# Decoder block: the mean term of the last normalisation moves into the residual, and the last stage is reordered

## The diff under test

The mean term leaves VectorE. GpSimd forms `fnmr`, the negated mean times the reciprocal deviation, multiplies `w_sum` by it for two blocks at a time (`shift`), and adds that to the residual, in place. VectorE's output is then one operation a block, sums times deviation plus residual, straight from PSUM. The last store is two halves, `squared` becomes bfloat16, and the four engines' orders are new.

```diff
             def write_out(c):
-                sp.wait_ge(out_added, 2 * c + 2)
-                sp.dma_start(out_v[c], xo[:]).then_inc(out_written, 16)
+                if c < END:
+                    sp.wait_ge(out_added, 2 * c + 2)
+                    sp.dma_start(out_v[c], xo[:]).then_inc(out_written, 16)
+                else:
+                    for i in range(2):
+                        sp.wait_ge(out_added, 2 * c + i + 1)
+                        sp.dma_start(out_v[c, :, 2 * i:2 * i + 2, :], xo[:, 2 * i:2 * i + 2, :]).then_inc(out_written, 16)
...
+            def residual(c):
...
+                pool.wait_ge(frstd_ready, BLK * (c + 1))
+                pool.tensor_tensor(fnmr[:], nmean[:], frstd[:, c % 2, :], ALU.mult).then_inc(nmr_done, 1)
+                pool.wait_ge(nmr_done, 3 * c + 1)
+                pool.wait_ge(x2_kept, c + 1)
+                for i in range(2):
+                    rows = slice(2 * i, 2 * i + 2)
+                    if c or i:
+                        pool.wait_ge(kept_done, 2 * c + i)
+                    pool.tensor_tensor(shift[:], w_sum[:, None, :].broadcast_to([P, 2, E]), fnmr[:, rows, None].broadcast_to([P, 2, E]),
+                                       ALU.mult).then_inc(nmr_done, 1)
+                    pool.wait_ge(nmr_done, 3 * c + i + 2)
+                    pool.tensor_tensor(x2_f[:, c % 2, rows, :], x2_f[:, c % 2, rows, :], shift[:], ALU.add).then_inc(kept_done, 1)
...
-            def f_centre(c):
+            def f_out(c):
                 dve.wait_ge(fp_done, HT * (c + 1))
-                dve.wait_ge(means_ready, BLK * (c + 1))
+                dve.wait_ge(kept_done, 2 * c + 2)
                 if c:
                     dve.wait_ge(out_written, 16 * c)
                 for blk in range(BLK):
-                    i = dve.scalar_tensor_tensor(out=xo[:, blk, :], in0=w_sum[:], scalar=nmean[:, c % 2, blk:blk + 1],
-                                                 in1=ps[:, 6 + blk // 2, (blk % 2) * E:(blk % 2 + 1) * E],
+                    i = dve.scalar_tensor_tensor(out=xo[:, blk, :], in0=ps[:, 6 + blk // 2, (blk % 2) * E:(blk % 2 + 1) * E],
+                                                 scalar=frstd[:, c % 2, blk:blk + 1], in1=x2_f[:, c % 2, blk, :],
                                                  op0=ALU.mult, op1=ALU.add)
-                i.then_inc(f_centred, 1)
-
-            def f_out(c):
-                if not 0 <= c < NCH:
-                    return
-                dve.wait_ge(f_centred, c + 1)
-                dve.wait_ge(frstd_ready, BLK * (c + 1))
-                dve.wait_ge(x2_kept, c + 1)
-                for blk in range(BLK):
-                    i = dve.scalar_tensor_tensor(out=xo[:, blk, :], in0=xo[:, blk, :], scalar=frstd[:, c % 2, blk:blk + 1],
-                                                 in1=x2_f[:, c % 2, blk, :], op0=ALU.mult, op1=ALU.add)
-                i.then_inc(out_added, 2)
+                    if blk % 2:
+                        i.then_inc(out_added, 1)
```

The orders, cut to what moves furthest. GpSimd: `residual(c - 2)` stands after `rstd_2(c + 1)`, before `probabilities(c, 4)`; `x1_plus_b` and `rstd_3` move from the end of a turn to the beginning of the next, `x2_plus_b` to its second half. VectorE: `f_out(c - 2)` stands where `f_centre(c - 2)` stood. ScalarE: squares of block 0 go into the turn before. TensorE:

```diff
             for c in range(-2, NCH):
-                q2(c, 1)
+                f_transpose(c - 2, 0)
                 f_transpose(c - 2, 1)
                 o2(c - 1, 0)
                 o2(c - 1, 1)
...
+                x_scores(c, 2)
+                if c == 1:
+                    prepare(4)
                 x_pT(c, 0)
-                x_scores(c, 2)
...
                     out_proj(c + 1, 1)
+                if c == 0:
+                    prepare(3)
...
                 x_values(c, 1)
-                f_transpose(c - 1, 0)
-                if c == -1:
-                    prepare(3)
-                if c == 0:
-                    prepare(4)
+                q2(c + 1, 1)
```

and ScalarE at the end of the kernel:

```diff
             gelu(END, 1)
             ft_high(END - 1, 7)
+            squares(END, 0)
             gelu(END, 2)
             gelu(END, 3)
             ft_high(END, 0)
+            squares(END, 1)
             ft_high(END, 1)
+            squares(END, 2)
             ft_high(END, 2)
+            squares(END, 3)
             ft_high(END, 3)
-            squares(END, 0)
             ft_high(END, 4)
-            squares(END, 1)
             ft_high(END, 5)
-            squares(END, 2)
             ft_high(END, 6)
-            squares(END, 3)
             ft_high(END, 7)
```

More of the change, by code:

```diff
@@ L61 @@
 ABS_EPS = 1e-6
-RING_PHASE = (("q2", 1, 0), ("o2", 0, -1), ("o2", 1, -1), ("pt", 0, 0), ("s", 4, 0), ("s", 5, 0), ("out", 0, 1), ("out", 1, 1),
[3 rows of a table removed]
+RING_PHASE = (("o2", 0, -1), ("o2", 1, -1), ("s", 4, 0), ("s", 5, 0), ("pt", 0, 0), ("out", 0, 1), ("out", 1, 1), ("pt", 1, 0),
[3 rows of a table added]
 NARROW = ()
@@ L256, in build @@
         o2T = sb("o2T", [P, KT, CH])
-        squared = sb("squared", [P, F])
+        squared = sb("squared", [P, F], BF16)
         gsum = sb("gsum", [P, BLK])
-        nmean = sb("nmean", [P, 2, BLK])
+        nmean = sb("nmean", [P, BLK])
+        fnmr = sb("fnmr", [P, BLK])
+        shift = sb("shift", [P, 2, E])
         gvar = sb("gvar", [P, BLK])
@@ L354, in build @@
         frstd_ready = sem("frstd_ready")
-        f_centred = sem("f_centred")
+        nmr_done = sem("nmr_done")
+        kept_done = sem("kept_done")
         hT_done = sem("hT_done")
@@ L507, in _ @@
                 write_out(c)
-            sp.wait_ge(out_written, 16 * NCH)
+            sp.wait_ge(out_written, 16 * (NCH + 1))
         @block.gpsimd
@@ L568, in x1_plus_b @@
                 pool.wait_ge(x1_added, 2 * c + 2)
+                if c == 0:
+                    pool.wait_ge(pv_done, GROUPS * UNITS)
                 if c:
@@ L623, in means_f @@
                 pool.wait_ge(gelu_done, BLK * c + blk + 1)
-                if c >= 2:
-                    pool.wait_ge(f_centred, c - 1)
-                pool.tensor_tensor(nmean[:, c % 2, blk:blk + 1], gsum[:, blk:blk + 1], mean_of[:], ALU.mult).then_inc(means_ready, 1)
+                pool.tensor_tensor(nmean[:, blk:blk + 1], gsum[:, blk:blk + 1], mean_of[:], ALU.mult).then_inc(means_ready, 1)
             def rstd_f(c, blk):
@@ L637, in rstd_f @@
                 pool.tensor_tensor(frstd[:, k, blk:blk + 1], fveps[:, blk:blk + 1], mhalf[:, 0:1], ALU.pow).then_inc(frstd_ready, 1)
+            def residual(c):
+                if not 0 <= c < NCH:
+                    return
+                pool.wait_ge(frstd_ready, BLK * (c + 1))
[10 more added lines that the diff above has]
+                    pool.tensor_tensor(x2_f[:, c % 2, rows, :], x2_f[:, c % 2, rows, :], shift[:], ALU.add).then_inc(kept_done, 1)
             pool.wait_ge(c_weights, C_LOADS)
@@ L642, in _ @@
             for c in range(-2, NCH):
-                if c == 0:
-                    pool.wait_ge(pv_done, GROUPS * UNITS)
+                rstd_f(c - 2, 1)
+                x1_plus_b(c)
+                rstd_3(c - 1)
+                rstd_f(c - 2, 2)
+                rstd_f(c - 2, 3)
                 probabilities(c, 2)
-                means_f(c - 2, 3)
                 probabilities(c, 3)
                 rstd_2(c + 1)
-                rstd_f(c - 2, 1)
-                rstd_f(c - 2, 2)
+                residual(c - 2)
                 probabilities(c, 4)
-                rstd_f(c - 2, 3)
-                x2_plus_b(c - 1)
                 probabilities(c, 5)
@@ L658, in _ @@
                 normalise(c + 2)
+                means_f(c - 1, 1)
+                means_f(c - 1, 2)
+                x2_plus_b(c - 1)
                 if c + 2 > 0:
@@ L661, in _ @@
                 probabilities(c + 1, 0)
-                means_f(c - 1, 1)
-                means_f(c - 1, 2)
+                rstd_f(c - 1, 0)
+                means_f(c - 1, 3)
                 probabilities(c + 1, 1)
[L665 to L669, removed]
+            rstd_3(END)
             rstd_f(END - 1, 1)
@@ L672, in _ @@
             rstd_f(END - 1, 3)
+            residual(END - 1)
             means_f(END, 0)
@@ L681, in _ @@
             rstd_f(END, 3)
+            residual(END)
         @block.scalar
@@ L871, in squares @@
                     act.wait_ge(frstd_ready, n - BLK + 1)
-                act.activation(squared[:], gl_tile(c, blk), ACT.Square, scale=1.0 / ROOT, bias=nmean[:, c % 2, blk:blk + 1],
+                act.activation(squared[:], gl_tile(c, blk), ACT.Square, scale=1.0 / ROOT, bias=nmean[:, blk:blk + 1],
                                accum_out=gvar[:, blk:blk + 1]).then_inc(squares_done, 1)
@@ L888, in _ @@
             for c in range(-2, NCH):
-                ft_high(c - 2, 1)
-                squares(c - 2, 0)
+                q2_copy(c, 1)
+                c_exp(c, 2)
                 squares(c - 2, 1)
+                squares(c - 2, 2)
+                c_exp(c, 3)
                 ft_high(c - 2, 2)
-                c_exp(c, 3)
                 ft_high(c - 2, 3)
+                squares(c - 2, 3)
                 pt_copy(c, 0)
-                squares(c - 2, 2)
+                c_exp(c, 4)
+                ft_high(c - 2, 4)
                 x2_apply(c - 1)
```

(100 more changed lines are left out.)

## The program it belongs to

```python
def _L0_ffn_ref(x, W_fc, ln_w, ln_b, W_proj):      # d = 256, h = 1024
    h = jnp.einsum('btd,hd->bth', x, absmean(W_fc))   # weights in {-1, 0, 1}
    h = jax.nn.gelu(h, approximate=False)
    h = layernorm(h, ln_w, ln_b)                      # over the 1024
    return jnp.einsum('bth,dh->btd', h, absmean(W_proj))
x = x + _L0_attn_ref(_layernorm(x), ...)
x = x + _L0_xattn_ref(_layernorm(x), ctx_1024, ctx_1024, ...)
x = x + _L0_ffn_ref(_layernorm(x), ...)
```

## The kernel as it stood

| | before |
|---|---|
| time, median of 3 | 1167.69 us |
| profiled execution: time, span | 1169.54 us, 1167.6 us |
| granted TensorE clock, mean | 0.991 |
| TensorE busy | 1133.1 us (97%) |
| VectorE busy | 992.8 us (85%) |
| ScalarE busy | 856.8 us (73%) |
| GpSimd busy | 303.9 us (26%) |
| chain that ended last | PE 88%, DVE 5%, ACT 4% |

### Profiler output for the unedited kernel

One profiled execution on the slowest core, in us unless ns is written; L12 is line 12 of the kernel. 1 busy time (PEld: TensorE's weight loads), 2 busy tenths in 40 slices (PEclk: granted clock), 3 DMA queues, 4 the chain that ended last, 5 costly groups with the idle time before them and its releaser, 6 DMA issues.

```text
span 1167.6 us, 19014 instructions
## 1 busy us (share of the span) xinstructions
PE 1133.1 (97%) x6664; PEld 597.5 (51%) x6664; DVE 992.8 (85%) x1863; ACT 856.8 (73%) x1606; POOL 303.9 (26%) x469
## 2 busy tenths in 40 slices
PE   8999999999999999999999999999899999999986
PEld 6544333333333333333333333344568778778776
DVE  5678899999999999999999999976768778878844
ACT  4312588888888888888888888876468877788874
POOL 2124010220220220220121000012665656565532
PEclk9999999999999999999999999999899999999998
DMA  5878113562321330340341300023301220200001
GB/s 180 267 217 234 75 21 51 112 138 31 62 47 23 65 60 7 66 60 14 58 61 33 45 7 11 7 67 83 89 26 33 76 70 4 73 19 19 1 19 37
DMA packets 45918, 74.98 MB, mean 64 GB/s; under 512 B 10112, under 2 KB 23808, under 8 KB 45824
## 3 DMA queue, kind: packets, MB, share of 16 engines
q1 hardware_dynamic: 36176, 46.50, 13.7%
q0 software_dynamic: 9648, 27.27, 13.6%
HBM read 47.53 MB, written 25.69 MB: 63 GB/s over the span
## 4 chain that ended last, share of the span: by engine, by line
PE 88%; DVE 5%; ACT 4%; issue 1%; DMA 1%; SPq 1%; POOL 0%; DVEq 0%; ACTq 0%; POOLq 0%
PE ps L1543 22%; PE ps L1556 22%; PE ps L1388 18%; PE ps L1427 10%; PE ps L1746 5%; PE ps L1664 2%; PE ps L1733 2%; PE ps L1676 2%; ACT ot L781 1%; ACT prob L718 1%; PE ps L1687 1%; PE ps L1593 1%; DVE maxes L1014 1%; DMA Ks<-qk_scratch 1%; PE ps L1527 1%
## 5 line engine op out<-in xcount | busy, mean ns | idle before, releaser
L1021 DVE TENSOR_REDUCE maxes<-ps 128x1 f32<-128x512 f32 x968 | 606.8, 683 | 31.7 <-PE ps L1427 15.4
L718 ACT ACTIVATE prob<-ps 128x512 f32<-128x512 f32 x1024 | 531.8, 603 | 119.2 <-PE ps L1543 117.7
L1543 PE MATMUL ps<-Qs,Ks 50*128 50x512 f32 x1024 | 377.0, 452 | 4.3 <-ACT prob L718 2.0
L1543 PEld LDWEIGHTS ps<-Qs,Ks 50*128 50x128 f32 x1024 | 168.3, 185 | 309.8 <-ACT prob L718 298.3
L1427 PE MATMUL ps<-Ks,Qs 48*128 48x512 f32 x1024 | 322.1, 432 | 3.0 <-DVE maxes L1014 2.6
L1556 PE MATMUL ps<-prob,V_all 128*32 128x512 f32 x2048 | 273.6, 606 | 0.0
L1427 PEld LDWEIGHTS ps<-Ks,Qs 48*128 48x128 f32 x1024 | 166.8, 186 | 50.5 <-DVE maxes L1014 15.9
L378 POOL DMA_DIRECT2D Qs<-qk_scratch x90 | 44.5, 502 | 466.5 <-PE ps L1556 466.3
L606 POOL TENSOR_TENSOR pe_<-pe_,rsum 128x512 f32<-128x512 f32 x64 | 68.4, 1076 | 78.1 <-DVE rsum L1232 78.1
L1746 PE MATMUL ps<-t_p,fT 128*128 128x256 f32 x512 | 77.1, 297 | 2.4 <-DVE fT L1271 2.4
L1204 DVE TENSOR_REDUCE nmx<-ps 128x8 f32<-128x512 f32 x64 | 43.6, 681 | 39.9 <-PE ps L1664 39.9
(11 more groups left out here) (153 smaller groups left out, 1276.2 us busy)
## 6 DMA issues: line engine op xcount, KB each, us to landing
qk_scratch<-parts SPq DMA_DIRECT2D x32, 512.0 KB, 5.2
Qs<-qk_scratch POOLq DMA_DIRECT2D x90, 128.0 KB, 5.2
Ks<-qk_scratch POOLq DMA_DIRECT2D x90, 128.0 KB, 7.5
o_scratch<-ot SPq DMA_DIRECT2D x128, 32.0 KB
x_in<-in_x SPq DMA_DIRECT2D x8, 512.0 KB, 7.0
on_raw<-o_scratch SPq DMA_DIRECT2D x8, 512.0 KB
r_raw<-r_scratch SPq DMA_DIRECT2D x16, 256.0 KB
out<-xo SPq DMA_DIRECT2D x8, 512.0 KB, 2.9
```

The lines of the kernel that those rows point to most:

```text
L718: act.activation(prob[:, U % 2, j // 2, j % 2, :], ps[:, ST_BANK[n], :], ACT.Exp).then_inc(exp_done, 1)
L1021: dve.tensor_reduce(maxes[:, qc, j * BLK + blk, half:half + 1], ps[:, MAX_BANK["tile", t], :], AX.X, ALU.max).then_inc(max_reduced, 1)
L1543: pe.matmul(ps[:, ST_BANK[n], :], stack(Ks[g], j, ROWS, slice(kb * P, (kb + 1) * P)), stack(Qs[g], j, ROWS, slice(qc * CH, (qc + 1) * CH)) ...
```

## Timing with the edit

Faster: a run takes 0.52% less time than it did.

The kernel takes 1161.99 us (median of 8 runs, 1159.57 to 1165.6), the kernel before beside it 1166.93 us (median of 8): 4.9 us more. The ratio of their means is 0.9948, 95% interval 0.9923 to 0.9973. Runs whose mean granted TensorE clock was the same differ as well: at 0.995 or 0.996, three runs of the kernel before took 1165.34 to 1165.62 us and five of the changed kernel 1160.71 to 1162.95 us.

The account below looks back on a forecast made before the run. TensorE was taken to bound the reordered stretch, so gains come only at its two ends: 2 + 1.5 + 1.7 + 0.3 = 5.5 us off 1167.7, giving 1162 us, range 1156 to 1168.

Parts of the forecast that it names:

- Start of the last stage: Before the second chunk's transposes and scores: TensorE's waits of 3.4 and 1.4 us get partly filled, 2 us of 4.8 gained.
- the two preparations: Weight-sum preparations, 3.7 us each, now after the output projections and behind the scores, where they can fill TensorE's waits.
- The filled turns: The six or so full turns of the chunk loop: TensorE is busy 41.3 of 41.3 us, so 0 gained.
- The last chunk's first projection: Last chunk: TensorE's 2.4 us wait on VectorE shortens by up to 1.7 us; 1.5 us counted together with the earlier squares.
- squares out of the way of the late high parts: Last chunk: four squares stand before high parts 1 to 3, not 4 to 7; 1.5 us together with the earlier projection.
- The output pass and the halved store: After the last projection: one VectorE operation fewer saves 1.7 us, and storing the first half earlier saves 0.3 us.
- The rival that I named: Added GpSimd work delays output and later transposes, about 1.5 us wait in eight chunks: 1176 us; over 1% slower, chance 0.05.

## Afterwards

### Why the total was right, and which steps were not

The forecast was 1162 us, in 1156 to 1168; the measured time is 1161.99 us, a gain of 4.9 us where 5.5 were summed. That the total is so close is in part luck, as misses of both signs cancelled. Against the 5.6 us by which the profiled last stage shrank: its start was put at 2 us and gave 1.7; the loop was put at nothing and gave 0.8; the last chunk up to the end of its projections was put at 1.5 and gave 3.0; what follows them was put at 2.0 and gave 0.1.

**The main cause.** VectorE's separate pass that adds the mean term, 1.66 us in the last chunks, is gone, and the new orders let GpSimd do that work in time. Both are needed. With the new orders and the old two-pass output the kernel took 1165.93 us, 2 us under the kernel before beside it (1168.01); with the new operation in the old orders it took 1191.43 us, 24 us over it (1167.55); with both it takes 1161.99. In the old orders the fourth square comes late, GpSimd's residual after it, VectorE's output waits 4.4 us for that, and TensorE 2.8 us for the banks, turn after turn. Of the stage's 5.6 us in the profiles, 1.7 stand there with the new orders alone, and 3.9 come with the operation: 1.4 in the loop and 2.4 behind the last chunk's first transpose, which is 22.3 us from the end before, 21.6 with the new orders and the old operation, and 19.2 with both. The change of `squared` to bfloat16 is no part of it: a square takes ScalarE 1.15 us with either type.

**Start of the last stage, 2 us from filled waits: the wrong reason.** I said that the two preparations, moved, would fill TensorE's waits of 3.4 and 1.4 us. The stretch did shrink by 1.7 us between the profiles, but TensorE's idle time there is 7.3 us against 7.5: the waits moved to other places. TensorE's busy time fell by 1.5 us, at a granted clock of 0.97 instead of 0.94. A run with the old orders in this stretch, the same wait of 3.4 us and no half clock took 55.4 us, as little as any. All six profiles with the new orders took 55.6 to 55.7 us. How often the kernel before has its half clock there isn't known from one profile; the mean clock of whole runs, 0.993 in the median of 26 runs before and 0.996 in that of 8 after, fits with its having it often, but attention varies in it too. Part of the 1.7 us may so belong to the orders; it was not won by filling waits.

**The filled turns, 0 us: missed by 0.3 us a turn.** A turn at TensorE busy 41.3 of 41.3 us did shrink, to 41.0. With the new orders and the old operation it is 41.10, so the orders give 0.2 of it and the lighter VectorE 0.1. About half of the five turns' 1.4 us is lost in the last two, partly filled ones: the stretch gained 0.7 us, and with the new orders alone it lost 0.7. "Busy" was taken for "at its peak"; the Trainium skill, "Perfetto Trace Analysis", section "Tensor Engine Instruction (MATMUL, LD_WEIGHTS)", says that the end times of TensorE's instructions are a model and not a measurement, and the trace agrees in so far as the same matmuls count less busy time in another order. Which reordering did it stays open.

**The last chunk's first projection up to 1.7 us sooner, and squares out of the way of the late high parts, 1.5 us for both together: half of what came.** The projection waited 0.66 us instead of 2.37 and stood 1.71 us sooner after the transpose; with the last but one chunk's output put back to two passes the wait was 2.37 us again. That part is right, and was counted too low. The projections then took 1.25 us less, 10.0 us for 11.3, but not by the squares. With the new operation and the squares at their old place TensorE was through them in 9.5 us, less than the 10.0 us with the squares moved, so the move gained nothing there. What made them long before is half clock, 1.2 GHz, for 3.4 us in their midst. It stands in all three profiles with a wait of 2.37 us ahead of them (the kernel before, the last but one chunk in two passes, and the new orders with the old operation; 11.2 to 11.3 us), and in none of the five with a wait of 0.66 us. Elsewhere some waits longer than that were not followed by half clock, so that this is three of three and not a rule. What the earlier squares do is to let GpSimd's residual end at 1151.7, 0.6 us before VectorE needs it; with the old orders the last output waited 4.8 us for it.

**The output pass and the halved store, 1.7 and 0.3 us: this step failed.** From the start of VectorE's last output to the end of the span it took 6.73 us before and 6.62 us after, 0.1 us less instead of 2.0. I took VectorE and its store for what ends last. The end is now GpSimd's: its residual work stands last in its program, and its closing drain ends 7.0 us after its last operation. With two more operations of GpSimd there, which nobody waits for, the end moved out by 2.3 us; with the last chunk computed in two passes on VectorE, and no GpSimd residual, it moved in by 0.5 us in the trace (1162.2 us in total, the same within the noise); with the last store whole the kernel took 1161.85 us, no slower. Where the store does end last, in the new orders with the old operation, its halves bring 0.7 us.

That drain also hides TensorE. With the last but one chunk alone put back to two passes the projections ended 2.9 us later, and the kernel took 1162.08 us, no longer. So the two gains at the end do not add up. From the last chunk's first transpose to the end it takes 21.6 us with two passes in every chunk, 19.6 with two in the last but one alone, 18.7 with two in the last alone, and 19.2 with one in each: in the very last chunk the new operation is better left out, by 0.5 us of the trace.

**The rival that I named**, GpSimd's residual holding the output and opening a wait in each chunk, is real, and the new orders are what keeps it away: the old ones, with the residual right behind the fourth deviation, have 2.8 us of wait a turn.

### What to carry to other kernels

Before shortening the last operation and its store, look at when each engine's program ends, its closing drain included: an engine whose last work is small and early can become the one that ends last. A move of work to an idle engine is priced by where its inputs become ready and who waits for its result, not by its load; here the same operation took 4 us off the time in the new orders, and put 24 us on in the old ones. Compare busy time and granted clock of a stretch before crediting its shortening to an order.

### What the runs showed that was not expected

- GpSimd's closing drain ended 6.9 to 7.0 us after its last operation in all eight profiles, whether that operation was of 128x1 or 128x512 elements. Its own length, 7.5 to 8.3 us, counts from its issue, at which the last operation still ran.
- In the last stage TensorE ran at half clock only around waits of about 2 us or more, for 3.4 to 6.8 us, and after its last matmul, but not around each such wait: around all six waits of 1.96 us that the new orders have near the start of the stage and all three of 2.37 us at the end; with the new operation in the old orders, around two of the five waits of 2.8 us in the loop and the one of 3.7 us, and not around one of 3.4 us that had half clock around it in the kernel before. After the waits of 0.7 us at the end there was none.
- GpSimd's addition of two full 128x512 tiles took 1.29 us and its product of two broadcast operands of that size 1.04 us. The Trainium skill, "GPSIMD Engine Reference", section 3.1, has about 2.6 cycles an element for two inputs, and 1.2 GHz, by which both would be near 1.11 us, an estimate from that page; the rows lie on either side of it.
